# Slab 1 at the opening of each gated layer: its centre written by VectorE and ScalarE instead of by DMA, its first two blocks multiplied in two other banks before slab 0's moved rows

**Profile.** The page is one execution under the profiler, slowest core; times in us unless marked ns, Lnnn a source line. Parts: engine busy times, 40 slices in busy tenths (PEclk is TensorE's granted clock), DMA queues, the critical chain, the costliest instruction groups (busy, mean ns, idle before and its releaser), DMA issues.

```text
span 404.3 us, 13352 instructions; the slowest of 8 cores (401.5 to 404.3 us)
## 1 busy us (share of the span) xinstructions
PE 358.8 (89%) x4990; PEld 326.5 (81%) x4990; DVE 282.1 (70%) x1281; ACT 187.4 (46%) x553; POOL 198.5 (49%) x415
## 2 busy tenths in 40 slices
PE   3589997579999997489999998599999989999996
PEld 3579993568898885378798995399999979999995
DVE  4856855698875659735576758777777767778775
ACT  3667536866665555535665554483134441111110
POOL 7211210155777676062655555355555545556674
PEclk9989999699999999689999999779999997999999
DMA  5876770152222000062222100000000000000101
GB/s 140 214 163 135 142 200 2 39 139 63 63 58 66 18 2 2 2 154 53 61 59 64 26 0 2 2 4 4 3 5 4 5 3 4 4 3 6 31 25 32
DMA packets 15475, 20.23 MB, mean 50 GB/s; under 512 B 8857, under 2 KB 9897, under 8 KB 15378
## 3 DMA queue, kind: packets, MB, share of 16 engines
q1 hardware_dynamic: 13376, 14.20, 14.9%
q0 software_dynamic: 1664, 4.82, 5.2%
q10 hardware_dynamic: 370, 0.35, 0.4%
HBM read 6.98 MB, written 0.79 MB: 19 GB/s over the span
## 4 chain that ended last, share of the span: by engine, by line
PE 54%; DVE 15%; POOL 11%; issue 9%; DMA 5%; ACT 4%; POOLq 0%; SPq 0%; DVEq 0%
PE bank L792 12%; PE bank L887 11%; POOL below L641 9%; PE bank L721 7%; PE bank L911 5%; PE bank L817 3%; PE bank L799 3%; PE bank L828 2%; DMA taps<-xh 2%; PE bank L826 2%; DMA x_rows<-in_x 2%; PE bank L930 2%; PE bank L846 2%; PE bank L681 2%; PE bank L838 1%
## 5 line engine op out<-in xcount | busy, mean ns | idle before, releaser
L887 PE MATMUL bank<-fronts,w_part 112*128 112x32 bf16 x2280 | 116.5, 182 | 4.3 <-DVE fronts L1551 1.7
L641 POOL TENSOR_TENSOR below<-fronts 112x64 f32<-112x64 f32 x258 | 75.3, 292 | 64.6 <-DVE fronts L1580 56.0
L887 PEld LDWEIGHTS bank<-fronts,w_part 112*128 112x128 bf16 x2280 | 90.7, 98 | 7.9 <-DVE fronts L1580 1.7
L911 PE MATMUL bank<-fronts,w_part 112*128 112x64 bf16 x1149 | 81.5, 199 | 0.0
L792 PE MATMUL bank<-w_conv,taps 128*128 128x288 f32 x504 | 77.3, 299 | 0.4 <-ACT v_ring L1096 0.2
L1580 DVE TENSOR_TENSOR fronts<-bank,below 112x32 f32<-112x32 f32 x508 | 75.5, 188 | 3.0 <-PE bank L887 2.1
L792 PEld LDWEIGHTS bank<-w_conv,taps 128*128 128x128 f32 x504 | 70.2, 188 | 2.0 <-ACT v_ring L1096 0.9
L911 PEld LDWEIGHTS bank<-fronts,w_part 112*128 112x128 bf16 x1149 | 58.9, 100 | 0.0
L555 POOL TENSOR_TENSOR qk_lo<-qk_now,qk_hi 128x384 fp32r<-128x384 f32 x30 | 31.5, 1052 | 41.2 <-ACT v_ring L1096 36.0
L1092 ACT CAST qk_hi<-bank 128x192 fp32r<-128x192 f32 x60 | 20.1, 335 | 34.6 <-PE bank L799 29.1
L930 PE MATMUL bank<-fronts,one_part 112*128 112x128 bf16 (+3 forms) x195 | 33.8, 228 | 0.4 <-DVE fronts L1580 0.2
(11 more groups left out here) (197 smaller groups left out, 670.7 us busy)
## 6 DMA issues: line engine op xcount, KB each, us to landing
taps<-xm SPq DMA_DIRECT2D x19, 160.0 KB, 2.5
taps<-xh SPq DMA_DIRECT2D x31, 80.0 KB, 2.4
taps<-xm SPq DMA_DIRECT2D x21, 63.0 KB, 2.7
taps_c<-taps SPq DMA_DIRECT2D x30, 40.0 KB, 2.0
taps_c<-taps SPq DMA_DIRECT2D x30, 36.0 KB, 2.0
raw<-in_raw_small SPq DMA_DIRECT2D x1, 720.0 KB, 7.5
raw<-in_taps SPq DMA_DIRECT2D x1, 720.0 KB, 9.1
raw<-in_raw_small POOLq DMA_DIRECT2D x1, 720.0 KB, 5.1
```

What stands on the lines that cost most here:

```text
L641: pool.tensor_tensor(below[0:SPAN, s % BELOWS, at:, :], fronts[0:SPAN, s, at:2, 1:1 + U], upper(s, at, 2 - at)[:, :, 1:1 + U], ALU.subtrac ...
L887: mm = pe.matmul(out, w_part[part][0:SPAN, 3 * way + du, :], front[:, :, du:du + U], start=first and du == 0, stop=last and du == 2, skip_ ...
L911: pe.matmul(rest_out(m, part, len(piece)), w_part[order][0:SPAN, 3 * rest_way(run_, m, part) + du, :], front[:, :, du:du + U], start=order ...
```

**Timings so far.**

| what | us |
| --- | --- |
| time before, median of 3 runs (lowest to highest) | 408.06 (408.04 to 409.02) |
| the profiled execution's own time | 406.23 |
| its span on the slowest core (core 5) | 404.3 |
| spans of the eight cores | 401.5 to 404.3 |
| PE busy | 358.8 (89%) |
| DVE / POOL / ACT busy | 282.1 / 198.5 / 187.4 |
| chain that ended last: share of PE / DVE / POOL / DMA | 54% / 15% / 11% / 5% |
| ACT's copy of slab 1's 64x640 half before, L992 | 0.72 |
| ACT's two operations for the next pair, L1005 and L1008 | 0.92 and 0.72 |

**Reference program.**

```python
def layer(x, w_hidden, b_hidden, w_dw, b_dw, gamma, beta, w_out, b_out):
    hidden = conv2d(x, w_hidden, b_hidden)                 # 1x1, 48 -> 288
    qkv = conv2d(hidden, w_dw, b_dw, groups=288, padding='SAME')   # 3x3
    q, k, v = split(qkv, 3, axis=1)
    out = irfft2(rfft2(patches8x8(q)) * rfft2(patches8x8(k)))
    normed = (out - mean(out, 1)) / sqrt(var(out, 1) + eps) * gamma + beta
    return conv2d(v * normed, w_out, b_out)                # 1x1, 96 -> 48
x = x + attention(group_norm(x))
x = x + layer1(group_norm(x))
x = x + layer2(group_norm(x))
x = x + scan(group_norm(x))
```

**Patch.** Slab 1 of the gated layers is no longer split into `xm` and moved. DVE writes its split straight into `taps[0:64, 1, 1]`, ACT writes the two 32-partition copies of its high part with two more copies, and a semaphore of ACT and `parts` stand for the moved centre. The shifts of slab 1 come directly behind this in DVE's order, ahead of the masks, the next pair and (L1) the products of layer 2's weights. GpSimd issues six DMAs for slab 1 instead of nine, and in L1 the two loads of `ones_rows` after them instead of before. On PE slab 1's blocks 0 and 1 get the banks `ps_f[2]` and `ps_f[3]`; their 18 passes over `taps` stand between slab 0's 36 and the wait for slab 0's moved rows, and their 4 passes over `taps_c` follow slab 0's last 8.

```diff
         xn_rows, first_normal, first_hi, first_shifted, xn_ready = sem("xn_rows"), sem("first_normal"), sem("first_hi"), sem("first_shifted"), sem("xn_ready")
         centre, centre_act, staged, slot_free = sem("centre"), sem("centre_act"), sem("staged"), sem("slot_free")
         parts, t_ready, c_ready = sem("parts"), [sem(f"t_ready{k}") for k in range(SLOTS)], [sem(f"c_ready{k}") for k in range(SLOTS)]
-        second_centre, second_rows = sem("second_centre"), sem("second_rows")
+        second_act, second_rows = sem("second_act"), sem("second_rows")
         att_conv, att_half, att_evac, gram_done, mix_ready = sem("att_conv"), sem("att_half"), sem("att_evac"), sem("gram_done"), sem("mix_ready")
         att_dve, att_pe, att_act, att_sub, att_exp = sem("att_dve"), sem("att_pe"), sem("att_act"), sem("att_sub"), sem("att_exp")
         v_turned, v_chan_ready, mixed, mix_added = sem("v_turned"), sem("v_chan_ready"), sem("mixed"), sem("mix_added")
...
             blk = blocks_of(i)
             return ps_f[2 * (i % 2) + n][:, 0:(blk.stop - blk.start) * CQ]
 
+        def conv_out(o, b):
+
+            return ps_f[b - 2] if o == 0 and b >= 2 else ps_f[b + 2] if o == 1 and b < 2 else ps_qkv[b % 2]
+
         def inverse_out(i):
             return ps_o if i < FIRST_HALF else ps_qkv[i - FIRST_HALF]
 
...
 
         def wait_centre_moved(eng, phase, o):
             if phase and o == 1:
-                eng.wait_ge(second_centre, 16 * 3 * phase)
+                eng.wait_ge(second_act, phase)
+                eng.wait_ge(parts, phase * PAIRS + 1)
             else:
                 wait(eng, t_ready[o % SLOTS], moved(phase, o)[0])
 
...
         def move_centre(eng, phase, o):
 
             k, e, h = o % SLOTS, (o // 2) % 2, HALF * (o % 2)
-            done = second_centre if phase and o == 1 else t_ready[k]
+            done = t_ready[k]
             eng.dma_start(taps[0:HALF, k, 1].bitcast(F32), xm[h:h + HALF, e].bitcast(F32)).then_inc(done, 16)
             eng.dma_start(taps[HALF:HALF + WHOLE, k, 1].bitcast(F32), xh[h:h + WHOLE, e].bitcast(F32)).then_inc(done, 16)
             if phase:
...
 
             k, e, h = o % SLOTS, (o // 2) % 2, HALF * (o % 2)
             done = second_rows if phase and o == 1 else c_ready[k]
-            src = xm[h + WHOLE:h + C, e] if o and dx == 1 else taps[WHOLE:C, k, dx]
+            src = xm[h + WHOLE:h + C, e] if dx == 1 and o > (1 if phase else 0) else taps[WHOLE:C, k, dx]
             for dy in range(2):
                 at = PART * (3 * dy + dx)
                 eng.dma_start(taps_c[at:at + PART, k, 0:STAGED - dy, :].bitcast(F32), src[:, dy:, :].bitcast(F32)).then_inc(done, 16)
...
             pool.wait_ge(slot_free, SLABS - 1)
             clear_edge()
             pool.wait_ge(gn_ready, NORM1 + 1)
-            for t in (rows_in, cols_in):
-                pool.dma_start(t[C:HALF, :, :], d["ones_rows"]).then_inc(ones_in, 16)
             for l in range(2):
                 pool.wait_ge(parts, (l + 1) * PAIRS + 1)
-                move_centre(pool, l + 1, 1)
                 move_rows(pool, l + 1, 1, 1)
                 pool.wait_ge(staged, (l + 1) * SLABS + 2)
                 move_rows(pool, l + 1, 1, 0)
                 move_rows(pool, l + 1, 1, 2)
+                if l == 0:
+                    for t in (rows_in, cols_in):
+                        pool.dma_start(t[C:HALF, :, :], d["ones_rows"]).then_inc(ones_in, 16)
                 for o in range(SLABS + 1):
                     run(gain, l, o - 2)
                     run(low, l, o, 0)
...
 
             def first_conv(l):
 
-                banks = [ps_qkv[0], ps_qkv[1], ps_f[0], ps_f[1]]
+                banks = [conv_out(0, k) for k in range(BLOCKS)]
                 for part in range(2):
                     for passes in ((1, 4, 7), (0, 3, 6, 2, 5, 8)):
                         if passes[0] == 1:
...
                         for k in (2 * part, 2 * part + 1):
                             for p in passes:
                                 pe.matmul(banks[k][:, 0:3 * CQ], pass_pixels(p, 0, k), w_conv[l][:, p, :], start=(p == 1), stop=False)
+                pe.wait_ge(staged, (l + 1) * SLABS + 2)
+                for b in range(2):
+                    for p in range(TAPS):
+                        pe.matmul(conv_out(1, b)[:, 0:3 * CQ], pass_pixels(p, 1, b), w_conv[l][:, p, :], start=(p == 0), stop=False)
                 pe.wait_ge(ones_set, 4 * l + 1)
                 pe.wait_ge(c_ready[0], moved(l + 1, 0)[1])
                 for k in range(BLOCKS):
...
                 blocks = [k] if o > 2 or k > 1 else [0, 1] if k == 0 else []
                 if k == 0:
                     pe.wait_ge(staged, (l + 1) * SLABS + o + 1)
-                for b in blocks:
-
-                    wait(pe, qkv_ready, BLOCKS * (m - 1) + b + 1 if o == 1 and b < 2 else BLOCKS * m + b - 1)
+                for b in blocks if o > 1 or k else []:
+
+                    wait(pe, qkv_ready, BLOCKS * (m - 1 if o == 1 else m) + b - 1)
                     for p in range(TAPS):
-                        pe.matmul(ps_qkv[b % 2][:, 0:3 * CQ], pass_pixels(p, o % SLOTS, b), w_conv[l][:, p, :], start=(p == 0), stop=False)
+                        pe.matmul(conv_out(o, b)[:, 0:3 * CQ], pass_pixels(p, o % SLOTS, b), w_conv[l][:, p, :], start=(p == 0), stop=False)
                 if k == 0:
                     wait_rows_moved(pe, l + 1, o)
                     if o in (1, 3, SLABS - 1):
                         pe.wait_ge(ones_set, 4 * l + {1: 2, 3: 3, SLABS - 1: 4}[o])
                 for b in blocks:
                     for p in range(TAPS, PASSES):
-                        mm = pe.matmul(ps_qkv[b % 2][:, 0:3 * CQ], pass_pixels(p, o % SLOTS, b), w_conv[l][:, p, :], start=False, stop=(p == PASSES - 1))
+                        mm = pe.matmul(conv_out(o, b)[:, 0:3 * CQ], pass_pixels(p, o % SLOTS, b), w_conv[l][:, p, :], start=False, stop=(p == PASSES - 1))
                     mm.then_inc(conv_done, 1)
 
             def spectrum(l, i):
...
                         act.copy(taps[HALF + WHOLE:128, 0, 1, lo:hi, 0:W - 1], xh[0:WHOLE, 0, lo:hi, 1:W]).then_inc(centre_act, 1)
                 act.wait_ge(edge_normal, phase + 1)
                 act.copy(xh[HALF:128, 0], xn[HALF:128, 0]).then_inc(edge_hi, 1)
+                if phase:
+                    act.wait_ge(edge_hi, phase + 1)
+                    act.copy(taps[HALF:HALF + WHOLE, 1, 1], xh[HALF:HALF + WHOLE, 0])
+                    act.copy(taps[HALF + WHOLE:128, 1, 1], xh[HALF:HALF + WHOLE, 0]).then_inc(second_act, 1)
 
             def normalise_x(phase, e):
                 k = e % 2
                 n = e + phase * PAIRS
                 wait(act, parts, n - 1)
-                if e >= 2:
+                if e > (2 if phase else 1):
                     wait_moved(act, phase, 2 * e - 4)
                     wait_moved(act, phase, 2 * e - 3)
 
...
 
             def save_qkv(l, o, k):
                 m = o + l * SLABS
-                ps = ps_f[k - 2] if o == 0 and k >= 2 else ps_qkv[k % 2]
+                ps = conv_out(o, k)
                 act.wait_ge(conv_done, BLOCKS * m + k + 1)
                 if k % 2 == 0:
 
...
                         dve.wait_ge(edge_clear, phase)
                     dve.wait_ge(centre_act, n)
                     shifted(phase, 0, rows, staged if part else first_shifted)
-                if phase:
-                    mask_ones(phase, 0, 0)
-                    mask_ones(phase, 1, STAGED - 1)
                 dve.wait_ge(edge_hi, phase + 1)
-                split_x(xm[HALF:, 0], slice(HALF, 128), 0).then_inc(parts, 1)
+                split_x(taps[0:HALF, 1, 1] if phase else xm[HALF:, 0], slice(HALF, 128), 0).then_inc(parts, 1)
 
             def stage(phase, o):
 
...
                 if l == 0:
                     dve.memset(taps[HALF + WHOLE:128, :, 0, :, 0].bitcast(F32), 0.0)
                 stage_first(l + 1)
+                stage(l + 1, 1)
+                mask_ones(l + 1, 0, 0)
+                mask_ones(l + 1, 1, STAGED - 1)
                 stage_pair(l + 1, 1)
                 if l == 0:
                     build_product(2, 0)
                     build_product(2, 1)
                     build_product(2, 2)
-                stage(l + 1, 1)
                 for o in range(SLABS):
                     if o == 0:
                         if l == 0:
```

**Estimate beforehand.** PE was taken to set the pace until slab 0's transform, which also needs ACT's saves and GpSimd's low parts. L2's 0.1 to 1 us and L1's 0.3 us made 0.1 to 1, likeliest 0.5: 407.5 us, range 406.2 to 408.8.

**Outcome.** About level: a run takes 0.47% more time than it did.

The changed kernel took 408.73 us (median of 20 runs) against 406.51 us for the kernel before, run beside it (20 runs); the ratio of runs compared with each other is 1.0047, 95% interval 1.0031 to 1.0063, or 1.9 us more (the two medians lie 2.2 us apart). The first three runs of the kernel before, 408.06 us, were at the upper end of its spread, so the ratio is what counts.

A forecast was written before the change was run, and what follows sets the result against it.

The forecast's parts named there:

- 0.1 for slower: Whole kernel: chance 0.10 of slower, against 0.60 for within 0.3% and 0.30 for faster by over 0.3%.
- the sign: Whole kernel: the change was to make it faster, by 0.1 to 1 us, 0.5 us likeliest.
- The sum for L2: L2 opening: last eight passes begin at 179.26, transform at about 183.3 against 183.4; gain 0.1 us, up to 1 us.
- One term of it: L2 opening: after ACT's last save, 3.0 us behind the eight passes' start, one low part takes 0.98 us.
- the two waits become one new wait: L2 opening: PE's waits for moved rows, 0.49 and 1.66 us, become one for ACT and GpSimd; gain 0.1 us.
- DVE has the same work as before, in another order: L1 opening: slab 0's inverse waits for DVE's product, so 0.3 us of a 0.9 us gain is left.
- strongest way to slower: L1: ACT's two added copies delay the next pair 1.4 us, the product 1 us or more: 409.3 us.

**Why the prediction of a small gain was wrong.**

The prediction was 407.5 us for 408.06 us before, a gain of 0.5 us, with 0.1 for slower. The measured 408.73 us lies in its range of 406.2 to 408.8 us, but the sign is wrong: run beside each other the change costs 1.9 us (0.47%).

**The main cause is the order on TensorE.** Putting slab 1's 18 passes ahead of slab 0's last eight delays slab 0's saves by their 2.6 us, and TensorE then waits for GpSimd's low parts. With the 18 passes moved back behind the eight and all else left as changed, the kernel took 0.9992 times the time before (0.9974 to 1.0010) instead of 1.0047, and L2 took 85.76 us instead of 87.82 us. (A kernel with the change's order, which only added two waits of VectorE, took 1.0051 times the time before, run beside it.) The engine-written centre and the two other banks do bring 2.1 us in L2 (from 87.86 us), and the order gives 2.1 us back; how much of the gain is the centre's and how much the banks' is not shown. Two smaller losses, 0.65 us in L1 and 0.87 us in the scan, remain either way. With them and no gain in L2 the change ends up slower.

**The sum for L2 was right as far as it went.** It put slab 0's transform 4.0 us behind the start of its last eight passes, and the gain at 0.1 us, up to 1 us where the clock rises early. Measured on the slowest core it was 181.97 - 177.91 = 4.06 us, and the transform came 13.6 us after the first pass (median) against 14.1 us. One term of it was not in its rows: it counted one low part (0.98 us) behind ScalarE's last save, where the kernel before shows both in a row, 1.97 us, done 5.0 us behind the start of the eight passes. In that kernel GpSimd was still issuing DMAs for slab 1 until 180.10 (core 5, first row). In the changed kernel its six issues ended at 175.33 (core 2, second row) and it began the first low part at 179.74, before the last save was done at 180.84. So 4.0 us came true for a reason that the prediction did not give.

```profile
177.89 2.21 POOL L438 DMA_DIRECT2D taps_c<-taps  x4 [2.55 <-DVE taps L1286]
```

```profile
172.19 3.14 POOL L443 DMA_DIRECT2D taps_c<-taps  x6 [11.97 <-DVE taps L1286]
```

**The step that failed in L2: "the two waits become one new wait", taken as equal in price.** Before, TensorE stood still for 0.49 and 1.66 us and ran on at 2.4 GHz. After, it stood still once for 2.3 to 2.6 us, and behind that the granted clock went to 1.2 GHz for 3.4 us on 16 of the 24 cores of three profiles that have this order (the changed kernel, and the same with two more waits of VectorE or five of GpSimd). What follows the transform in L2 then took 75.3 to 75.9 us, not 73.8 us. It struck the cores whose transform came early, 12.6 to 13.4 us after the first pass (13.6 to 14.1 us on the others), for which the prediction had forecast the largest gain. Twelve matmuls of no use in the wait took the fall away on all eight cores, and the kernel took 1.0023 times the time before instead of 1.0047; part of that is a transform that came earlier in this kernel's profile for a reason not shown. The Trainium skill, in TensorE: Matmul & The Clock Gate, section HAM oscillation, tells of waits between bursts of matmuls that bring the clock back down, so that the next burst starts slow; the trace agrees, with a standstill of 2.30 us and a granted clock of 0.65 behind it, though eight of the 24 cores stood still as long without a fall.

**In L1 the step failed that left 0.3 us of gain because "DVE has the same work as before, in another order".** L1 took 0.65 us more (0.3 us against a second profile with unchanged openings, 88.41 us). Moving the 18 passes back and filling the wait both left it at 88.7 to 88.8 us, so neither order nor clock is the cause. The timelines show a queue: VectorE's shifts of slab 1 (0.9 us), and 0.35 and 0.37 us of waiting for ScalarE with its two added copies, now stand ahead of VectorE's products of layer 2's weights. ScalarE rounds those weights before it saves slab 0, so it saves later. Timeline of ACT on core 0, where slab 0's first pass was at 74.02 us before and at 75.87 us after; the kernel before:

```profile
79.61 2.85 ACT L1013 CAST w_conv<-raw 128x864 fp32r<-128x864 f32 x3 [1.92 <-DVE raw L1346]
...
82.57 0.32 ACT L1092 CAST qk_hi<-bank 128x192 fp32r<-128x192 f32 x1
```

and the changed kernel:

```profile
82.96 2.86 ACT L1026 CAST w_conv<-raw 128x864 fp32r<-128x864 f32 x3 [1.92 <-DVE raw L1356]
85.73 0.31 ACT L1105 CAST qk_hi<-bank 128x192 fp32r<-128x192 f32 x1
```

The rounding starts 7.1 us after the first pass instead of 5.6 us, and the save follows it without a gap, at 9.9 instead of 8.6 us. The low parts end at 13.4 instead of 12.7 us, and the product that slab 0's inverse needs starts at 17.9 instead of 17.5 us. These 0.4 us are traced; the rest of the 0.65 us is not. Two added copies alone, in the kernel before, made L1 1.46 us longer and the kernel 1.0028 times as long. This was the prediction's "strongest way to slower", which it took to cost 1 us or more on the product; in the change itself it and VectorE's shifts together cost 0.4 us.

VectorE cannot make up for it, since in both kernels what it does next ends only behind the low parts. The kernel before on core 0, timelines of VectorE and GpSimd:

```profile
84.25 2.52 DVE L1501 TENSOR_TENSOR w_out<-w_outT,w_out 96x64 fp32r<-96x64 f32 x1
...
84.69 1.99 POOL L555 TENSOR_TENSOR qk_lo<-qk_now,qk_hi 128x384 fp32r<-128x384 f32 x2
```

An operation that takes 0.22 us elsewhere took 2.52 us and ended 0.09 us behind GpSimd's two. The Trainium skill says in SBUF — State Buffer, section Who interferes with whom, that a VectorE instruction with two inputs in SBUF contends with a GpSimd instruction that reads SBUF. The long row agrees with it, but by the record VectorE's operation began 0.44 us ahead of GpSimd's first, and no run here took the overlap away.

In the changed kernel this operation is done before the low parts begin, and VectorE waits for the DMAs that move the next slab's centre. Core 0, GpSimd's second low part and VectorE's first operation behind that wait:

```profile
88.24 1.00 POOL L560 TENSOR_TENSOR qk_lo<-qk_now,qk_hi 128x384 fp32r<-128x384 f32 x1 [0.18 <-ACT v_ring L1109]
...
88.98 0.60 DVE L1298 CAST taps<-taps 128x630 fp32r<-128x630 f32 x1 [2.11 <-DMA taps<-xh]
```

On six of the eight cores this shift began between 12.5 and 13.1 us after the first pass and ended 0.34 or 0.35 us behind the second low part, whenever it had begun. On the two others the DMAs landed only at 13.3 and 13.5 us, and the product came at 17.94 and 18.17 us. So later low parts and later DMAs (issued 6.1 us after the first pass instead of 5.5 us) set the product nearly together, both behind the same queue of VectorE, and no run separates them.

**The scan was not in the prediction at all, a term put at nothing.** It took 0.87 us more on a path that the diff does not touch, at single steps in which VectorE is late by 0.2 to 0.3 us: six in the changed kernel, two others in the kernel before. Net of those two they add 1.0 us on core 1, whose scan took 0.98 us more. Two fulfilled waits more on VectorE made the unchanged scan 0.49 us slower in the kernel before and 0.54 us faster in the changed one, and moved the late steps. Five waits on GpSimd, two copies on ScalarE and TensorE's order or its twelve added matmuls moved none of them: all eight cores of every profile with the same list of VectorE instructions are late at the same steps. So the loss hangs on how many instructions VectorE has ahead of the scan. What happens at these points stays open; that instructions are fetched there was only supposed.

**What to carry to other kernels.**

Before work is put into a wait, ask what else starts at the end of the work that it displaces: here slab 0's evacuation had two slow engines behind it, and the filler belonged behind the last eight passes, not ahead of them. Do not join two short standstills of TensorE into one long one, as the clock behind it has a price too. Where a change moves work between engines, follow each in-order queue it joins up to the next thing that the other engines need, and allow for half a microsecond or more, either way, when an engine gets a few instructions more or fewer ahead of a long chain of small steps.

**What the runs showed of the hardware that was not expected.**

- A standstill of 2.3 to 2.6 us was followed by 3.4 us at the lower clock on 16 of 24 cores in L2, at a price of 1.5 to 2.1 us. In the kernel before the openings, with their short standstills, show no such fall in its profile; three of 16 do in the profile that only added two waits, and four of 16 in the one that added two ScalarE copies.
- Two fulfilled waits of one engine ahead of a 147 us scan changed its length by 0.5 us, up in one kernel and down in the other. VectorE's late steps in the scan lie 30 to 32 steps apart (33, 65, 96, 126, 157, 189 in the changed kernel; 220, 250 in the kernel before) and are the same on all eight cores.
